# Layer-0 attention's opening: weights waited for in three groups, most of x loaded last, clearing split over two engines, GpSimd's opening jobs reordered

## The chip, the cores and the metric

One NeuronCore of a Trainium2 chip runs the whole program in a single launch. The metric is the device time in microseconds, the median of three runs. The engines are TensorE (PE; its weight loads are PEld), VectorE (DVE), ScalarE (ACT), GpSimd (POOL) and SyncE (SP), which here issues the loads.

## What is computed

Four layers of cross-attention and feed-forward run in turn over `x` of 8 x 256 x 256 (batch, tokens, width). The change is in the first of these eight stages, layer 0's attention over a context of the same shape, with 16 heads of 16 columns:

```python
def _L0_xattn_ref(query, key, value, mask, Wq, bq, Wk, bk, Wv, bv, Wo, bo):
    q = _split_heads(query @ Wq + bq)
    k = _split_heads(key @ Wk + bk)
    v = _split_heads(value @ Wv + bv)
    scores = jnp.einsum('bhqd,bhkd->bhqk', q, k) / jnp.sqrt(jnp.float32(DK))
    scores = jnp.where(mask[:, None, :, :] == 0, jnp.float32(-1000000000.0), scores)
    p_attn = jax.nn.softmax(scores, axis=-1)
    x = jnp.einsum('bhqk,bhkd->bhqd', p_attn, v)
    x = x.transpose(0, 2, 1, 3).reshape(query.shape[0], -1, D)
    return x @ Wo + bo
...
x = x + _L0_xattn_ref(_layernorm(x, axis=-1), ctx_1024, ctx_1024, mask_BxSxS2_ik1, ...)
x = x + _L0_ffn_ref(_layernorm(x, axis=-1), ...)
```

The other seven stages (a ternary feed-forward, an attention with memory, a feed-forward with mixed weights, a gated attention, two routed mixtures, a bidirectional attention) are untouched.

## The kernel before

`x` stays on the chip for all stages as 16 tiles of 128 tokens, two per batch. Each stage is a function with one instruction stream per engine, written out by hand; streams meet only at semaphores, and a barrier of all engines ends the stage. `stage_l0_attention` runs over 8 batches; each has 8 units of two heads, so 64 units in all.

Numbers that enter products in full precision are split into a high part (ScalarE copies it, rounded) and a low part (VectorE subtracts), and a product of two split operands is three matmuls per block of 128 rows (`product_split`, L137 to L139). So `wk`, `wq` and `wv` are split once at the start, the context by GpSimd (`split_context`, L265 and L267), the turned `xn` by ScalarE and VectorE, and the values by GpSimd into a cleared buffer `v` (`split_v`, L274 and L280). `v` has two halves, for even and odd batches; only the columns of a head are written, the rest has to be zero, and so GpSimd clears both halves first (L297, 128x4096 numbers each).

Work outside the units is a list of jobs. The opening does six for batch 0, in the order `FIRST`: `turn` (the transposed `xn`), key and query projections `kq` 0 and 1, the values `v`, then `kq` 2 and 3. TensorE does each job's products, ScalarE its `high_job`, VectorE its `low_job`. Scores of units 0 and 1 follow `kq` 0, those of unit 2 follow `kq` 1. Then comes the loop over units: TensorE turns the probabilities (`turn(U)`, L539), multiplies them with the values of the unit before (L552), makes the scores of unit U + 3 (L525) and perhaps a job for the next batch. For the turn of a unit, VectorE has taken the row maximum (`row_max`, L354), ScalarE the exponentials with their sums (`exp`, L449), VectorE the reciprocals (`invert_sums`, L362), and GpSimd has multiplied (`normalize`, L291). After it ScalarE copies the turned block (`high_probsT`, L456) and VectorE subtracts (`low_probsT`, L366).

SyncE issues the loads in program order: the first two tiles of x, the context of batch 0, eight small and large weights, the mask, the other 14 tiles of x (`x_loaded`), `wo` in eight pieces of 16 partitions, the zero-fill of the 5 MB scratch array `x_sorted` in HBM, and then, behind waits, the context and mask of the next batch. All weights, `wo` among them, count on one semaphore `w_loaded`, and ScalarE, VectorE and GpSimd's `add_bo` wait for its full count.

GpSimd's opening is `rstd(0)` (the reciprocal deviation of batch 0's layer norm, L113), `split_context(0)`, the two clearings, `rstd(1)`, `split_v(0)`, `normalize(0)`, then the loop over units. VectorE's opening is batch 0's norm (`norm_statistics`, L93 to L101; `norm_apply`, L107), the low parts of `wk` and `wq` (L391), low job 0, that of `wv`, the mask (`lower`), low jobs 1 to 5 with the row maxima of units 0 to 2, then batch 1's statistics and norm, and `invert_sums(0)`. TensorE's first `turn` waits for `normalize(0)` and for all six low jobs, since it reuses their banks.

## Time and profile before

| | |
|---|---|
| median of 3 runs | 2539.43 us (2532.69, 2539.43, 2540.09) |
| the profiled execution's own time | 2527.54 us |
| its span, first to last instruction | 2525.8 us |
| mean granted TensorE clock | 0.902 |
| busy: PE, DVE, ACT, POOL | 81%, 60%, 45%, 35% |
| PE busy in tenths, first six slices of 63 us | 3 8 9 8 9 4 |
| granted clock in tenths, the same slices | 8 9 9 9 9 8 |
| end of layer-0 attention's last VectorE instruction | 356.6 us |

The page divides the span into 40 slices of 63 us. The attention of layer 0 covers the first five and most of the sixth; the first slice holds the opening, and TensorE is busy in three tenths of it. DMA is busy for half of that slice (175 GB/s) and nearly idle in the four after it. The sections of the page on the costliest lines are of little use for a change to the opening, because its instructions run once; what matters there has to be read from the timeline and the waits.

### The profile page before, as it was taken

Reading aid. Unit: us, or ns where it says so; the run is one execution under the profiler, and the core shown is the slowest. Engines: PE = TensorE matmul, PEld = TensorE weight load, DVE = VectorE, ACT = ScalarE, POOL = GpSimd, SP = SyncE. Lnnn points to the kernel's source line nnn. Section 1 sums busy time; section 2 is a strip of 40 time slices with the busy share of each in tenths; the row PEclk is TensorE's granted clock in tenths of the full one; section 3 lists DMA queues with packets and bytes.
Section 4 is the critical chain, followed back from the end, with each engine's and each line's share of the span. In section 5 each row is a group of like instructions: output and inputs, shape, how many; then the busy total and the mean of one; then the engine's idle time right before and its main releaser. Section 6 shows DMA issues by size and latency. Waiting matters only on the chain. (4 is left out here: it accounts for less than half of the span.)

```text
span 2525.8 us, 37688 instructions
## 1 busy us (share of the span) xinstructions
PE 2036.9 (81%) x12717; PEld 1718.4 (68%) x12724; DVE 1511.9 (60%) x3422; ACT 1127.5 (45%) x2503; POOL 894.6 (35%) x678
## 2 busy tenths in 40 slices
PE   3898944549999899999699989679978979835990
PEld 3787842237777677777588867568978968733880
DVE  4988857747888887777553126644434454463552
ACT  2777734436777667777313533113322322211550
POOL 3666522344455444444200000253244240035414
PEclk8999985769999999999899999779999989956995
DMA  5000010020000000000152010022222130003423
GB/s 175 14 18 14 6 44 0 0 82 5 9 5 9 22 5 10 5 9 1 37 189 82 0 42 17 36 103 106 76 76 108 46 101 34 17 34 107 150 66 108
DMA packets 57890, 124.24 MB, mean 49 GB/s; under 512 B 10860, under 2 KB 36477, under 8 KB 54534
## 3 DMA queue, kind: packets, MB, share of 16 engines
q1 hardware_dynamic: 30566, 86.25, 9.8%
q10 hardware_dynamic: 21024, 19.15, 2.4%
q0 software_dynamic: 6144, 16.79, 2.1%
q8 instruction: 96, 1.57, 0.3%
q14 instruction: 60, 0.49, 0.1%
HBM read 96.46 MB, written 25.69 MB: 48 GB/s over the span
## 5 line engine op out<-in xcount | busy, mean ns | idle before, releaser
L937 POOL TENSOR_TENSOR c_probs<-c_probs,c_rsums 128x1024 f32<-128x1024 f32 x128 | 242.3, 1894 | 259.3 <-DVE c_rsums L1023 259.3
L113 POOL TENSOR_TENSOR rstd<-var,minus_half 128x2 f32<-128x2 f32 (+2 forms) x46 | 41.4, 899 | 563.7 <-DVE var L101 563.7
L1027 DVE TENSOR_TENSOR c_probsT<-bank,c_probsT 128x1024 fp32r<-128x1024 f32 x128 | 156.0, 1219 | 137.8 <-ACT c_probsT L1143 137.4
L1138 ACT ACTIVATE c_probs<-bank,c_negmax 128x512 f32<-128x512 f32 x256 | 174.5, 685 | 44.9 <-DVE c_negmax L1019 44.2
L1143 ACT ACTIVATE c_probsT<-bank 128x1024 fp32r<-128x1024 f32 x128 | 131.3, 1026 | 82.9 <-PE bank L1277 82.9
L1019 DVE TENSOR_REDUCE c_negmax<-bank 128x2 f32<-128x1024 f32 x128 | 155.9, 1218 | 3.0 <-PE bank L1268 1.1
L291 POOL TENSOR_TENSOR a_probs<-a_probs,a_rsums 128x1024 f32<-128x1024 f32 x64 | 121.7, 1902 | 100.4 <-DVE a_rsums L362 100.4
L1292 PE MATMUL bank<-c_probsT,c_v 128*128 128x256 f32 x1024 | 141.2, 292 | 9.7 <-DVE c_probsT L1027 3.9
L1277 PE MATMUL bank<-ident,c_probs 128*128 128x128 f32 x1024 | 136.5, 277 | 15.2 <-POOL c_probs L937 8.0
L1292 PEld LDWEIGHTS bank<-c_probsT,c_v 128*128 128x128 f32 x1024 | 129.3, 194 | 20.2 <-issue 11.9
L1277 PEld LDWEIGHTS bank<-ident,c_probs 128*128 128x128 f32 x1024 | 114.1, 142 | 32.5 <-issue 20.0
L449 ACT ACTIVATE a_probs<-a_sm,a_negmax 128x256 f32<-128x256 f32 x256 | 126.4, 498 | 0.0
L1268 PE MATMUL bank<-c_k,c_q 64*128 64x512 f32 x768 | 124.4, 428 | 1.5 <-DVE c_k L986 1.5
L2241 DVE TENSOR_TENSOR f_h<-bank,f_act_out 128x512 f32<-128x512 f32 x54 | 37.3, 691 | 135.6 <-PE bank L139 135.6
L137 PE MATMUL bank<-f_w_split,f_xT 128*128 x228 | 90.7, 398 | 20.4 <-POOL f_w_split L2085 20.4
L539 PE MATMUL bank<-ident,a_probs 128*128 128x128 f32 x512 | 72.7, 289 | 36.0 <-POOL a_probs L291 30.6
L366 DVE TENSOR_TENSOR a_probsT<-bank,a_probsT 128x1024 fp32r<-128x1024 f32 x64 | 78.0, 1218 | 35.4 <-ACT a_probsT L456 35.3
L2457 PE MATMUL bank<-f_w_split,f_hT 128*128 (+1 forms) x324 | 96.1, 297 | 2.2 <-DVE f_hT L2263 2.2
L2083 POOL CAST f_w_split<-f_w_stage 128x4352 fp32r<-128x4352 f32 x9 | 34.4, 3822 | 178.9 <-PE bank L2459 175.1
L456 ACT ACTIVATE a_probsT<-bank 128x1024 fp32r<-128x1024 f32 x64 | 65.7, 1026 | 69.7 <-PE bank L539 68.7
L354 DVE CUSTOM_DVE_ANT_0 a_sm<-bank,a_lowered 128x256 f32<-128x256 f32 x256 | 92.6, 417 | 3.0 <-PE bank L525 2.8
L539 PEld LDWEIGHTS bank<-ident,a_probs 128*128 128x128 f32 x512 | 60.8, 148 | 42.7 <-POOL a_probs L291 38.4
(484 smaller groups left out, 6099.5 us busy)
## 6 DMA issues: line engine op xcount, KB each, us to landing
f_w_stage<-in_L_w SPq DMA_DIRECT2D x9, 2176.0 KB, 7.9
d_pieces<-in_L_tw SPq DMA_DIRECT2D x32, 512.0 KB, 4.5
h_w_stage<-in_L_w SPq DMA_DIRECT2D x8, 1024.0 KB, 5.2
x_sorted<-zero SPq DMA_DIRECT2D x1, 4992.0 KB, 21.2
y_sorted<-h_y ACTq DMA_DIRECT2D x39, 128.0 KB, 1.7
y_sorted<-f_y ACTq DMA_DIRECT2D x38, 128.0 KB, 1.7
h_xs<-x_sorted ACTq DMA_DIRECT2D x35, 128.0 KB, 2.1
f_xs<-x_sorted ACTq DMA_DIRECT2D x34, 128.0 KB, 2.0
```

Of the source, the lines that this page charges most:

```text
L291: pool.tensor_tensor(both, both, rsums[:, U % 4].rearrange("p a t -> p (a t)").unsqueeze(2).to_broadcast([P, 2 * TPB, S]), ALU.mult).then_ ...
L449: act.activation(probs[:, U % NB, a, t], sm[:, U % 3, a, t], ACT.Exp, bias=negmax[:, U % 4, a, t:t + 1], accum_out=sums[:, U % 4, a, t:t + ...
L539: ins = pe.transpose(turned_p[:, a, at:at + P], probs[:, U % NB, a, t, c * P:(c + 1) * P], sh.ident[:])
L937: pool.tensor_tensor(probs[:, U % NB], probs[:, U % NB], rsums[:, U % 4].unsqueeze(2).to_broadcast([P, 2, SK]), ALU.mult)\
L1019: dve.tensor_reduce(negmax[:, U % 4], s_p[U % 2], AX.X, ALU.max, negate=True).then_inc(max_ready, 1)
L1027: dve.tensor_tensor(probsT[:, :, 1, U % TPB], turned_p, probsT[:, :, 0, U % TPB].bitcast(F32), ALU.subtract)\
L1138: act.activation(probs[:, U % NB, par], s_p[U % 2][:, par], ACT.Exp, bias=negmax[:, U % 4, par:par + 1], accum_out=sums[:, U % 4, par:par ...
L1143: act.activation(probsT[:, :, 0, U % TPB], turned_p, ACT.Copy).then_inc(probsT_high, 1)
L1268: ins = pe.matmul(s_p[U % 2][:, par], q[rows, a, m, t * P:(t + 1) * P], k[rows, b, m], start=(n == 0), stop=(n == 2))
L1277: ins = pe.transpose(turned_p[:, par, c * P:(c + 1) * P], probs[:, U % NB, par, c * P:(c + 1) * P], sh.ident[:])
L1292: ins = pe.matmul(values_p[:, par * S:(par + 1) * S], v[:, i % 2, kt, 2 * m + par], probsT[:, par, hl, :, kt * P:(kt + 1) * P], start=(kt ...
L2457: pe.matmul(out, high, w_out(n, c, 0), start=(c == 0), stop=False)
```

## The change

The weights count on three semaphores: `kq_loaded` (wk, wq, bq, bk, low_rows), `wv_loaded` (wv, bv) and `wo_loaded` (bo and wo). SyncE issues them in this order, the mask between the first and the second, the bulk of x between the second and the third. ScalarE and VectorE wait for the first group before they split `wk` and `wq`, and ScalarE for the second before `wv`; `add_bo` and TensorE's out jobs wait for the third. VectorE clears the half of `v` for even batches ahead of everything, GpSimd the other half ahead of `rstd(0)`. GpSimd then does `rstd(0)`, `split_context(0)`, `normalize(0)`, `split_v(0)`, `rstd(1)`. VectorE does `invert_sums(0)` behind the row maximum of unit 2, and batch 1's statistics behind low job 3 (the value job), where it waits for the bulk of x; `norm_apply(1)` stays behind low job 5. On ScalarE, `exp(0)` stands behind high job 2 instead of 3; high job 3 is the value job, for which ScalarE does nothing, so that its instructions stand as before.

```diff
@@ -186,20 +186,19 @@
         sm, rowmax = sb("sm", [P, 3, 2, TPB, S]), sb("rowmax", [P, 2, 2, TPB])
         negmax, sums, rsums = sb("negmax", [P, 4, 2, TPB]), sb("sums", [P, 4, 2, TPB]), sb("rsums", [P, 4, 2, TPB])
         attT = sb("attT", [P, M0, S])
-        (w_loaded, w_high, w_ready, bias_ready, v_cleared, first_x_loaded, x_loaded, ctx_loaded, mask_loaded, lowered_ready,
+        (kq_loaded, wv_loaded, wo_loaded, w_high, w_ready, bias_ready, v_cleared, first_x_loaded, x_loaded, ctx_loaded, mask_loaded, lowered_ready,
          ctx_high, ctx_ready, stats, stats_ready, rstd_ready, xn_ready, job_ps, job_high, q_bias_ready, job_ready, v_high, v_ready,
          s_ps, s_read, max_ready, exp_ready, rsums_ready, probs_ready, probsT_ps, probsT_high, probsT_ready, values_ps, att_ready,
          bo_added, x_done) = semaphores(
-            nc, ctx, "a", "w_loaded w_high w_ready bias_ready v_cleared first_x_loaded x_loaded ctx_loaded mask_loaded lowered_ready "
+            nc, ctx, "a", "kq_loaded wv_loaded wo_loaded w_high w_ready bias_ready v_cleared first_x_loaded x_loaded ctx_loaded mask_loaded lowered_ready "
             "ctx_high ctx_ready stats stats_ready rstd_ready xn_ready job_ps job_high q_bias_ready job_ready v_high v_ready "
             "s_ps s_read max_ready exp_ready rsums_ready probs_ready probsT_ps probsT_high probsT_ready values_ps att_ready "
             "bo_added x_done")
         bank, psum = sh.bank, sh.psum
         s_p, turned_p, values_p = [psum[:, 0:2], psum[:, 2:4]], psum[:, 4:6], bank[6]
-        WEIGHTS = [(wk, "L0_wk"), (wq, "L0_wq"), (wv, "L0_wv"), (bq, "L0_bq"), (bk, "L0_bk"), (bv, "L0_bv"), (bo, "L0_bo"),
-                   (low_rows, "L0_low_rows")]
+        KQ = [(wk, "L0_wk"), (wq, "L0_wq"), (bq, "L0_bq"), (bk, "L0_bk"), (low_rows, "L0_low_rows")]
+        V = [(wv, "L0_wv"), (bv, "L0_bv")]
         HALVES = 2 * P // PAD0
-        LOADS = 16 * (len(WEIGHTS) + HALVES)
 
         FIRST = [("turn", 0, 4), ("kq", 0, 7), ("kq", 1, 5), ("v", 0, 6), ("kq", 2, 4), ("kq", 3, 7)]
         SCORES_AFTER = {1: [0, 1], 2: [2]}
@@ -239,12 +238,15 @@
             x = tiles(sh.X[:], NT)
             sp.dma_start(x[:, 0:TPB], d["x"][:, 0:TPB]).then_inc(first_x_loaded, 16)
             sp.dma_start(ctxT[:], d["ctxT"][:, 0:KD, :]).then_inc(ctx_loaded, 16)
-            for dst, name in WEIGHTS:
-                sp.dma_start(dst[:], d[name]).then_inc(w_loaded, 16)
+            for dst, name in KQ:
+                sp.dma_start(dst[:], d[name]).then_inc(kq_loaded, 16)
             sp.dma_start(mask[:], d["mask"][:, 0:TPB, :]).then_inc(mask_loaded, 16)
+            for dst, name in V:
+                sp.dma_start(dst[:], d[name]).then_inc(wv_loaded, 16)
             sp.dma_start(x[:, TPB:NT], d["x"][:, TPB:NT]).then_inc(x_loaded, 16)
+            sp.dma_start(bo[:], d["L0_bo"]).then_inc(wo_loaded, 16)
             for n in range(HALVES):
-                sp.dma_start(wo[n * DK0:(n + 1) * DK0], d["L0_wo"][n // 2 * PAD0:n // 2 * PAD0 + DK0]).then_inc(w_loaded, 16)
+                sp.dma_start(wo[n * DK0:(n + 1) * DK0], d["L0_wo"][n // 2 * PAD0:n // 2 * PAD0 + DK0]).then_inc(wo_loaded, 16)
             sp.dma_start(sh.x_sorted.rearrange("(i p) d -> p i d", p=P), sh.zero[:].unsqueeze(1).to_broadcast([P, MAX_TILES, D]))\
               .then_inc(sh.zeroed, 16)
             for b in range(1, B):
@@ -282,7 +284,7 @@
 
             def add_bo(b):
                 pool.wait_ge(xn_ready, b + 1)
-                pool.wait_ge(w_loaded, LOADS)
+                pool.wait_ge(wo_loaded, 16 * (HALVES + 1))
                 pool.tensor_tensor(tiles(x_batch(sh, b)), tiles(x_batch(sh, b)), over_tiles(bo[:]), ALU.add).then_inc(bo_added, 1)
 
             def normalize(U):
@@ -291,14 +293,13 @@
                 pool.tensor_tensor(both, both, rsums[:, U % 4].rearrange("p a t -> p (a t)").unsqueeze(2).to_broadcast([P, 2 * TPB, S]),
                                    ALU.mult).then_inc(probs_ready, 1)
 
+            pool.memset(v[:, 1].bitcast(F32), 0.0).then_inc(v_cleared, 1)
             rstd(0)
             split_context(0)
-            for b in range(2):
-                pool.memset(v[:, b].bitcast(F32), 0.0).then_inc(v_cleared, 1)
-            rstd(1)
+            normalize(0)
             pool.wait_ge(v_cleared, 2)
             split_v(0)
-            normalize(0)
+            rstd(1)
             for U in range(UNITS):
                 i, u = divmod(U, NU)
                 if U + 1 < UNITS:
@@ -381,10 +382,11 @@
                     dve.wait_ge(job_ps, 1 + job_of["turn", 0, b - 1])
                 layernorm_apply(dve, sh, lambda t: x_tile(sh, b * TPB + t), xn, rstd_ready, xn_ready, b)
 
+            dve.memset(v[:, 0].bitcast(F32), 0.0).then_inc(v_cleared, 1)
             dve.wait_ge(first_x_loaded, 16)
             norm_statistics(0)
             norm_apply(0)
-            dve.wait_ge(w_loaded, LOADS)
+            dve.wait_ge(kq_loaded, 16 * len(KQ))
             dve.tensor_scalar(bqs[:], bq[:], DK0 ** -0.5, None, ALU.mult).then_inc(bias_ready, 1)
             for n, (w, w_split) in enumerate(((wk, wk_split), (wq, wq_split))):
                 dve.wait_ge(w_high, n + 1)
@@ -400,10 +402,12 @@
                 low_job(n)
                 for U in SCORES_AFTER.get(n, []):
                     row_max(U)
-            dve.wait_ge(x_loaded, 16)
-            norm_statistics(1)
+                if n == 2:
+                    invert_sums(0)
+                if n == 3:
+                    dve.wait_ge(x_loaded, 16)
+                    norm_statistics(1)
             norm_apply(1)
-            invert_sums(0)
             for U in range(UNITS + 1):
                 i, u = divmod(U, NU)
                 if U + 1 < UNITS:
@@ -456,17 +460,18 @@
                 act.activation(probsT[:, U % 2, 0].rearrange("p a k s -> p (a k s)"), turned_p.rearrange("p a n -> p (a n)"), ACT.Copy)\
                    .then_inc(probsT_high, 1)
 
-            act.wait_ge(w_loaded, LOADS)
+            act.wait_ge(kq_loaded, 16 * len(KQ))
             act.activation(wk_split[:, 0], wk[:], ACT.Copy).then_inc(w_high, 1)
             act.activation(wq_split[:, 0], wq[:], ACT.Copy).then_inc(w_high, 1)
             high_job(0)
+            act.wait_ge(wv_loaded, 16 * len(V))
             for c in range(KD):
                 ins = act.activation(wv_split[:, 0, c].rearrange("p (h e) -> p h e", h=H), own(wv[:, c]), ACT.Copy)
             ins.then_inc(w_high, 1)
             act.wait_ge(bias_ready, 1)
             for n in range(1, len(FIRST)):
                 high_job(n)
-                if n == 3:
+                if n == 2:
                     exp(0)
             exp(1)
             for U in range(UNITS + 1):
@@ -491,6 +496,7 @@
                     pe.wait_ge(xn_ready, b + 1)
                     ins = transpose_batch(pe, sh, ps, xn)
                 elif kind == "out":
+                    pe.wait_ge(wo_loaded, 16 * (HALVES + 1))
                     pe.wait_ge(att_ready, 2 * b + 2)
                     for t in range(TPB):
                         ins = product(pe, ps[:, t * D:(t + 1) * D], [attT[:, m, t * P:(t + 1) * P] for m in range(M0)],
```

On GpSimd, the opening of the stage stood like this before (`rstd` is L113, L265 and L267 split the context, L274 and L280 the values, L291 is `normalize`):

```order
L113 ISA
L113 TENSOR_TENSOR rstd<-var,minus_half 128x2
L265 CAST a_ctx_split<-a_ctxT 128x512
L267 TENSOR_TENSOR a_ctx_split<-a_ctxT,a_ctx_split 128x512
L297 MEMSET a_v 128x4096 x2
L113 TENSOR_TENSOR rstd<-var,minus_half 128x2
L274 CAST a_v<-a_v_full 128x4x16 x8
L280 TENSOR_TENSOR a_v<-a_v_full,a_v 128x4x16 x8
L291 TENSOR_TENSOR a_probs<-a_probs,a_rsums 128x1024 x2
```

and stands like this with the change, where the same lines are L267 and L269, L276 and L282, L293:

```order
L296 MEMSET a_v 128x4096
L113 ISA
L113 TENSOR_TENSOR rstd<-var,minus_half 128x2
L267 CAST a_ctx_split<-a_ctxT 128x512
L269 TENSOR_TENSOR a_ctx_split<-a_ctxT,a_ctx_split 128x512
L293 TENSOR_TENSOR a_probs<-a_probs,a_rsums 128x1024
L276 CAST a_v<-a_v_full 128x4x16 x8
L282 TENSOR_TENSOR a_v<-a_v_full,a_v 128x4x16 x8
L113 TENSOR_TENSOR rstd<-var,minus_half 128x2
L293 TENSOR_TENSOR a_probs<-a_probs,a_rsums 128x1024
```

One of the two clearings has left GpSimd and the other stands ahead of `rstd(0)`; the first `normalize` has moved ahead of `split_v(0)`, and the second `rstd` behind it.

On SyncE, the loads behind those of x's first tiles and the context stood like this before:

```order
L243 DMA a_wk<-in_L_wk 128x1024
L243 DMA a_wq<-in_L_wq 128x1024
L243 DMA a_wv<-in_L_wv 128x1024
L243 DMA a_bq<-in_L_bq 128x4
L243 DMA a_bk<-in_L_bk 128x4
L243 DMA a_bv<-in_L_bv 128x512
L243 DMA a_bo<-in_L_bo 128x256
L243 DMA a_low_rows<-in_L_low_rows 128x1
L244 DMA a_mask<-in_mask 128x512
L245 DMA X<-in_x 128x3584
L247 DMA a_wo<-in_L_wo 16x1024 x8
L248 DMA x_sorted<-zero 128x39x256
```

and with the change like this:

```order
L242 DMA a_wk<-in_L_wk 128x1024
L242 DMA a_wq<-in_L_wq 128x1024
L242 DMA a_bq<-in_L_bq 128x4
L242 DMA a_bk<-in_L_bk 128x4
L242 DMA a_low_rows<-in_L_low_rows 128x1
L243 DMA a_mask<-in_mask 128x512
L245 DMA a_wv<-in_L_wv 128x1024
L245 DMA a_bv<-in_L_bv 128x512
L246 DMA X<-in_x 128x3584
L247 DMA a_bo<-in_L_bo 128x256
L249 DMA a_wo<-in_L_wo 16x1024 x8
L250 DMA x_sorted<-zero 128x39x256
```

The value weights and their bias have moved behind the mask, `bo` behind x; the zero-fill keeps its place at the end.

## Rows read from the trace of the kernel before

**Rows 1.** Waits, 0 to 60 us: engine, line, waited for: total us, times, longest

```profile
ACT a_wk_split L460 <- DMA a_wo<-in_L_wo: 17.7, 1, 17.7
...
PE bank L539 <- POOL a_probs L291: 10.0, 1, 10.0
```

**Rows 2.** Timeline, opening: start us, us, engine line operation [idle before <-releaser]

```profile
8.78 8.93 DVE L107 TENSOR_SCALAR a_xn<-X,mv,rstd 128x256 f32<-128x256 f32 x2 [0.85 <-POOL rstd L113]
...
22.18 1.06 ACT L460 ACTIVATE a_wk_split<-a_wk 128x1024 fp32r<-128x1024 f32 x1 [17.67 <-DMA a_wo<-in_L_wo]
...
26.38 0.55 PE L137 MATMUL bank<-a_ctx_split,a_wk_split 128*128 128x256 f32 x1 [7.50 <-DVE a_xnT L332]
```

**Rows 3.** Timeline of GpSimd, 8 to 56 us

```profile
8.72 0.60 POOL L265 CAST a_ctx_split<-a_ctxT 128x512 fp32r<-128x512 f32 x1
...
10.60 6.96 POOL L297 MEMSET a_v<- 128x4096 f32 x2
47.84 0.70 POOL L113 TENSOR_TENSOR rstd<-var,minus_half 128x2 f32<-128x2 f32 x1 [30.27 <-DVE var L101]
48.50 1.69 POOL L274 CAST a_v<-a_v_full 128x64 fp32r<-128x64 f32 x8
...
52.47 3.75 POOL L291 TENSOR_TENSOR a_probs<-a_probs,a_rsums 128x1024 f32<-128x1024 f32 x2
```

**Rows 4.** Timeline: the turns of units 0, 1, 63, and ScalarE's first copy

```profile
54.42 1.97 PE L539 MATMUL bank<-ident,a_probs 128*128 128x128 f32 x8 [9.97 <-POOL a_probs L291]
...
56.43 1.02 ACT L456 ACTIVATE a_probsT<-bank 128x1024 fp32r<-128x1024 f32 x1 [9.15 <-PE bank L539]
...
58.86 1.94 PE L539 MATMUL bank<-ident,a_probs 128*128 128x128 f32 x8 [0.27 <-DVE a_probsT L366]
...
346.69 1.07 PE L539 MATMUL bank<-ident,a_probs 128*128 128x128 f32 x8 [0.76 <-DVE a_probsT L366]
```

**Rows 5.** Timeline of VectorE: ends of row_max(2), value job, idle, last job

```profile
40.01 0.17 DVE L358 TENSOR_SCALAR a_negmax<-a_rowmax 128x4 f32<-128x4 f32 x1
41.07 0.69 DVE L324 TENSOR_TENSOR a_v_full<-bank,a_bv 128x512 f32<-128x512 f32 x1 [0.90 <-PE bank L139]
43.94 0.41 DVE L336 TENSOR_SCALAR a_q_bias<-a_q_high,a_low_rows,a_bqs 128x256 f32<-128x256 f32 x1 [2.18 <-ACT a_q_high L441]
...
46.08 0.41 DVE L340 SCALAR_TENSOR_TENSOR a_qT<-bank,a_q_bias 128x256 fp32r<-128x256 f32 x1
```

**Rows 6.** DMA issues of 0 to 14 us: KB each, median us from issue to landing

```profile
X<-in_x SPq DMA_DIRECT2D x1, 1792.0 KB, 11.1
...
X<-in_x SPq DMA_DIRECT2D x1, 256.0 KB, 3.3
...
a_mask<-in_mask SPq DMA_DIRECT2D x1, 256.0 KB, 6.1
```

**Rows 7.** Lines L691 and L701, ns min/median/max: VectorE over 128x4096

```profile
L691 DVE TENSOR_REDUCE b_wsum<-b_w x1: 4420/4420/4420, 368.2 to 368.2; 128x2 f32<-128x4096 f32 x1
...
L701 DVE TENSOR_SCALAR b_w<-b_w x1: 2294/2294/2294, 376.3 to 376.3; 128x4096 f32<-128x4096 f32 x1
```

**Rows 8.** Stretches of 4 us: length, busy PE, PEld, DVE, ACT, POOL; PEclk, DMA share, GB/s

```profile
4.00:8.00 4.00, 0.00 (x0) 0.00 (x0) 1.17 (x5) 0.51 (x1) 0.00 (x0) 1.00 0.89 245
8.00:12.00 4.00, 0.00 (x0) 0.00 (x0) 3.22 (x2) 0.00 (x0) 3.90 (x4) 1.00 1.00 376
```

**Rows 9.** Timeline of SyncE's issues, 0 to 15 us

```profile
3.22 0.39 SPq L240 DMA_DIRECT2D X<-in_x  x1
...
8.91 0.43 SPq L244 DMA_DIRECT2D a_mask<-in_mask  x1
...
14.04 15.83 SPq L252 DMA_DIRECT2D a_ctxT<-in_ctxT  x1
```

**Rows 10.** Tile a_ctxT, 0 to 25 us: its two loads

```profile
DMA to landing us min/median/max: 3.6/12.5/21.4
```

**Rows 11.** Stretch 54 to 63 us, same columns as Rows 8

```profile
54.00:63.00 9.00, 8.31 (x42) 7.16 (x44) 4.53 (x13) 5.63 (x16) 5.94 (x5) 0.52 0.11 31
```

## The prediction

> **What bounds the kernel now.** I read the page's slices first, then the waits of the first 60 us, then the timeline of each engine there. TensorE is the busy engine of the whole kernel, but the change touches only layer 0's opening, where TensorE mostly stands. Two waits make up that idleness [rows 1]. The first holds ScalarE until a DMA of `wo` lands, though ScalarE wants `wk`: every weight shares one semaphore. The second holds TensorE's first `turn` for GpSimd's `normalize(0)`.
>
> *First gate.* `xn` is finished at 17.7, `turn` follows it without waiting for weights, and ScalarE starts on them at 22.18; the first key/query product starts at 26.38, so gate to product is 4.20 us [rows 2]. VectorE's second `xn` instruction is inside a row of 8.93 us for two, while GpSimd runs its context split and both clearings until 17.56 [rows 3]; VectorE ends 0.15 us behind them. I read this as VectorE being held, not computing.
>
> *Second gate.* GpSimd finished clearing at 17.56 and idled 30 us behind `rstd(1)`, which needs statistics that VectorE makes only after its last opening job. Then come `rstd(1)`, `split_v(0)` and `normalize(0)` in that order, from 47.84 on [rows 3]. TensorE's `turn(0)` starts at 54.42 [rows 4], yet VectorE's last opening job ended at 46.08 + 0.41 = 46.49 [rows 5]. That is 7.93 us.
>
> **The change, part by part.**
>
> *Clearing shared.* GpSimd clears one half (6.96 / 2 = 3.5 us), VectorE the other, both from about 3.2, before x arrives at 3.2 + 3.3 = 6.5 [rows 6, 9] (3.2 is SyncE's first issue, an estimate for the other engines). No row shows VectorE clearing. On the same 128x4096 elements it takes 2.29 us (scalar operation) to 4.42 (reduction) [rows 7]. I take 4.4: GpSimd's clearing, the nearest operation, is not nearer to the low end, and the high end is the careful one. So VectorE is free at 7.6 and statistics start 1.1 us later than now. The Trainium skill, page "VectorE: DVE Perf Modes", section "Zero memsets can be issued as uint32 (trn2)", says that a memset takes a cycle per element; 4,096 of them at the 0.96 GHz that the page "SBUF — State Buffer" gives are 4.3 us (an estimate), which would leave the sum as it is.
>
> *The xn chain.* Now `rstd(0)` is followed by the split's two instructions and then the clearing; the split takes 8.72 to 10.60 = 1.9 us [rows 3]. Moved 1.1 us later, it runs from 9.8 to 11.7, and there GpSimd stops, so VectorE's `xn` should end at about 11.8 instead of 17.71: 5.9 us earlier. That shortens the end only if weights come too.
>
> *Weights in three groups.* The key/query group (wk, wq, bq, bk, low_rows) stands behind x's first tiles and the context: 256 + 256 + 512 + 512 KB = 1.57 MB and some KB. The DMA engines moved 245 GB/s in 4 to 8 and 376 in 8 to 12 [rows 8]: 0.98 MB by 8.0, so 1.57 by 9.6. What lands trails what was moved: by 1.1 us for x's first 0.26 MB (moved by 5.4, landed 6.5); by 2.4 us for the mask, which lands at 8.91 + 6.1 = 15.05 [rows 9, 6], at 2.75 MB of the queue, reached at 12.6 by the next stretch's rate (an estimate). Between them I take 1.9: the group lands at 11.5. Bounds: 10.5 and 15.05, the latter because the mask is behind this group in both orders. VectorE is free at 11.8, and ScalarE's copy of `wk` (1.06 us, [rows 2]) comes before VectorE's subtraction anyway, so the gate decides: product at 11.5 + 4.2 = 15.7 instead of 26.38, **10.7 us earlier**. Free with it: ScalarE's new wait for wv and bv (2.6 MB, so before the mask's old 15.05) stands before its copies of `wv`; those fed the value job, 12 us behind the first product, so 4 us of lateness would be hidden. What waits behind it on ScalarE is the first `kT` copy, 3.0 us after the product starts (19 us).
>
> *The bulk of x last, and statistics earlier.* VectorE now waits for x between value job and third key/query job, at 41.76 - 10.7 = 31.1. x was issued right behind the mask, at 9.4, and landed 11.1 later, at 20.5 [rows 6]; it is issued as early as before, so the wait costs nothing. Its ceiling is the landing of the context's refill, which stands behind it and the zero-fill in the queue, 14.04 + 21.4 = 35.4 [rows 9, 10]: 4.3 us. The statistics themselves (46.49 to the 47.84 of `rstd(1)`, 1.4 us) fit in VectorE's idle 2.2 us there [rows 5].
>
> *GpSimd's new order.* `invert_sums(0)` comes after `row_max(2)`, which ends at 40.2 [rows 5], so at 29.6; `normalize(0)` 29.6 to 31.5 (half of the 3.75 row). `split_v(0)` needs the value job, 41.76 - 10.7 = 31.1, and takes 52.47 - 48.50 = 4.0: to 35.5. `rstd(1)` 0.7: to 36.2. `turn(0)` then waits for neither but for VectorE's last job, 46.49 - 10.7 = 35.8 [rows 5]: it starts at 35.9 instead of 54.42. Second gate: **7.8 of its 7.93 us** go. What is late next: VectorE must pass `norm_apply(1)` (36.2 to 37.0) and `invert_sums(1)` before `low_probsT(0)`, but the latter needs ScalarE's copy of the turned block, at 35.9 + 1.97 + 1.0 = 38.9 [rows 4]. `normalize(1)` ends at 39.1, and `turn(1)` now comes 4.44 us behind `turn(0)` [rows 4], so at 40.3. Covered by 1.2 us. The second `split_context` falls at 39.1, and its data land at that 35.4: 3.7 us of cover. If that went, it would hold `normalize(2)`, one for one.
>
> *Removed waits at `wo`, `bo`.* TensorE's first out job runs far behind their landing at 22. Zero.
>
> From `turn(1)` on, 62 units follow at 4.64 us each [rows 4], with unchanged order and inputs, and the stage ends in a barrier, so the lead stays. Sum: 10.7 + 7.8 = **18.5 us**. The profiled execution took 2527.54 us (span 2525.8): 2509.0. It lies 11.9 under the median of the runs, 2539.43, against which I forecast 2539.4 - 18.5 = **2521**.
>
> **The rivals.**
>
> *A: the clearings exclude each other.* VectorE's hold at 8.78 shows that the two engines can exclude each other for whole instructions. Were VectorE's clearing held the same way, it would end at 3.2 + 3.5 + 4.4 = 11.1, `xn` at 15.3 and, with the bias (0.2), two subtractions and `xnT` (the gate's 4.20 less the first copy's 1.06: 3.1), the product would start at 18.6: 2.9 us of the gain lost, **2524**. Against it: a clearing reads nothing, unlike the held instruction. The Trainium skill, page "SBUF — State Buffer", section "Who interferes with whom", says that the shared port pair is an exclusive lock, taken by VectorE's two-port modes, and that an instruction with at most one SBUF input outside them does not contend. The held row agrees with the lock (17.71 against 17.56); for a clearing on VectorE no run here shows anything yet.
>
> *B: the weights land late.* If the rings serve the later transfers alongside, the first group lands at the mask's 15.05 and the product starts at 19.3: gain 14.9, **2525**. For it: the lag grew from 1.1 to 2.4 us along the queue.
>
> *C: the clock keeps its higher level.* The granted clock was 0.52 in 54 to 63 [rows 11], the 1.2 GHz level, after TensorE had stood 10 us. With no such pause `turn(0)` may take 1.07 us instead of 1.97 [rows 4]; `normalize(1)` at 39.1 then limits it to about 0.9: **2520**.
>
> *D, slower: the clock falls inside the units.* A turn of eight took 1.97 us there, 1.07 late in the stage [rows 4]; TensorE is busy nine tenths of a unit, so a unit goes from 4.64 to 0.9 x 4.64 x 1.8 = 7.5, 2.9 more. It eats the gain from the seventh such unit on, and nine or more beyond those of now end over 0.3% slower: at twelve, 35 - 18.5 = 16.5 more, **2556**. For it: an opening with other pauses leads to other clock phases. Against: pauses in the units stay as they are.
>
> *E: it does not do what it says*: the lead is absorbed by the refill of the context and mask (SyncE is held 15.83 us at 14.04 [rows 9]). If these landed with 10 us more delay, 6 us are lost: **2527**.
>
> **How the numbers follow.** Forecast 0.64, A 0.12, B 0.11, C 0.07, E 0.03, D 0.03. Runs of one kernel spread by 7.4 us (2532.69 to 2540.09), so 0.3%, 7.6 us, is about what can be told from no change. Low end: weights at 10.5 make VectorE decide, 0.6 more, and the clock's 0.9: 20 us; less the 7.4 of spread: 2512. High end: B's 2525 and some 5 us of spread, since the median of now lies near its upper end: 2530. Faster by over 0.3% needs a gain of 7.6: all but D, less one in twenty for spread: 0.93; same 0.05; slower 0.02.
>
> **What would show it.** ScalarE's first copy near 11.5 and the first product near 15.7; `xn` within half a microsecond of GpSimd's split's end; GpSimd's `normalize` before its `split_v`, and TensorE's idle time before its first `turn` down from 10 us to some 2, ended by VectorE. `turn(1)` at 40.3, and stage end near 338 instead of 356.6. Wrong it would be if the clearings stood one behind the other, if the product started after 19, or if `turn(1)` led by 18 and the stage's end did not.

## The result, and the profile after

The changed kernel took 2520.89 us (median of 7 runs, 2519.5 to 2528.44); the kernel before, in runs beside it, 2539.43 (7 runs, 2528.99 to 2541.1). The ratio is 0.9942 with a 95% interval of 0.9924 to 0.9959, so between 10 and 19 us faster; the medians are 18.5 us apart.

| | before | changed |
|---|---|---|
| the profiled execution's own time | 2527.54 us | 2519.5 us |
| its span | 2525.8 us | 2517.5 us |
| end of VectorE's second `xn` instruction (batch 0) | 17.71 | 11.71 |
| ScalarE starts on `wk` (the gate) | 22.18 | 12.40 |
| first key/query product | 26.38 | 16.60 |
| `turn(0)` starts | 54.42 | 37.02 |
| `turn(1)` starts | 58.86 | 40.56 |
| end of layer-0 attention (VectorE) | 356.64 | 333.29 |

Timeline of the changed kernel, the first gate (start us, us, engine, line, operation, in brackets the idle time before it and what ended it), which answers to [rows 2, 3]:

```profile
3.23 3.51 POOL L296 MEMSET a_v<- 128x4096 f32 x1 [0.89 <-POOL ident L160]
...
4.16 3.47 DVE L385 MEMSET a_v<- 128x4096 f32 x1 [4.16 <-PEq L56]
...
7.55 0.69 DVE L93 BATCH_NORM_STATS2 bn<-X 128x6 f32<-128x256 f32 x2
...
9.68 2.03 DVE L107 TENSOR_SCALAR a_xn<-X,mv,rstd 128x256 f32<-128x256 f32 x2 [0.85 <-POOL rstd L113]
...
10.30 1.26 POOL L269 TENSOR_TENSOR a_ctx_split<-a_ctxT,a_ctx_split 128x512 fp32r<-128x512 f32 x1
...
12.40 1.06 ACT L464 ACTIVATE a_wk_split<-a_wk 128x1024 fp32r<-128x1024 f32 x1 [7.89 <-DMA a_low_rows<-in_L_low_rows]
...
16.60 0.55 PE L137 MATMUL bank<-a_ctx_split,a_wk_split 128*128 128x256 f32 x1 [3.72 <-DVE a_xnT L333]
```

The two clearings overlap. VectorE's statistics follow its own at once, and its two `xn` instructions take 2.03 us instead of 8.93; they end at 11.71, 0.15 us behind GpSimd's context split (10.30 + 1.26), as they ended 0.15 us behind the clearings before. The gate opens on a DMA of its own group.

The same timeline at the second gate, which answers to [rows 3, 4, 5]:

```profile
30.58 1.89 POOL L293 TENSOR_TENSOR a_probs<-a_probs,a_rsums 128x1024 f32<-128x1024 f32 x1 [19.02 <-DVE a_rsums L363]
...
32.42 1.48 POOL L276 CAST a_v<-a_v_full 128x64 fp32r<-128x64 f32 x8
...
33.98 2.35 POOL L282 TENSOR_TENSOR a_v<-a_v_full,a_v 128x64 fp32r<-128x64 f32 x8
...
36.29 0.70 POOL L113 TENSOR_TENSOR rstd<-var,minus_half 128x2 f32<-128x2 f32 x1
...
36.47 0.41 DVE L341 SCALAR_TENSOR_TENSOR a_qT<-bank,a_q_bias 128x256 fp32r<-128x256 f32 x1
...
37.02 1.07 PE L545 MATMUL bank<-ident,a_probs 128*128 128x128 f32 x8 [2.31 <-DVE a_qT L341]
...
38.01 1.89 POOL L293 TENSOR_TENSOR a_probs<-a_probs,a_rsums 128x1024 f32<-128x1024 f32 x1 [1.02 <-DVE a_rsums L363]
...
40.56 1.07 PE L545 MATMUL bank<-ident,a_probs 128*128 128x128 f32 x8 [1.21 <-DVE a_probsT L367]
```

GpSimd works in the new order, and TensorE's idle time before `turn(0)` is 2.31 us, ended by VectorE's last opening job, not 9.97 ended by GpSimd.

The lead is 18.3 us at `turn(1)`, 23.35 at the end of the stage, and 8.3 at the end of the profiled execution. So the profile and the medians seem to tell different stories, and the code between those points is the same. Where the 15 us went is read by stage. The largest piece is the attention of layer 3 (640 matmuls, ahead of the last mixture). The columns are the stretch, its length, busy time and instructions of PE, PEld, DVE, ACT and POOL, the granted clock, the DMA share and GB/s. Before:

```profile
2073.20:2209.70 136.50, 121.12 (x640) 103.51 (x640) 60.72 (x196) 29.50 (x75) 3.45 (x5) 0.94 0.10 35
```

and in the changed kernel:

```profile
2052.00:2199.30 147.30, 132.01 (x640) 111.36 (x640) 60.79 (x196) 29.50 (x75) 3.44 (x5) 0.87 0.10 32
```

The same instructions took 10.8 us longer at a granted clock of 0.87 instead of 0.94. The gated attention of layer 2 (1483.3 to 1615.7 before) took 3.5 us longer at 0.91 instead of 0.95, and the last mixture 2.1 longer at 0.73 instead of 0.75; the other stages gave 1.4 back. Whether the change does this is a question of its own; a second trace of the kernel before answers it below.

### The profile page after: what moved, and what is told of

Same layout as the page of the kernel before. It is cut to its first block and busy times, and to the rows that moved or that the text cites. A ratio compares the mean times of both kernels' runs of the same rounds, so it can differ in the third digit from the quotient of the medians.

```text
span 2517.5 us, 37695 instructions
## 1 busy us (share of the span) xinstructions
PE 2056.7 (82%) x12724; PEld 1730.7 (69%) x12724; DVE 1509.9 (60%) x3423; ACT 1127.6 (45%) x2503; POOL 891.2 (35%) x677
## 3 DMA queue, kind: packets, MB, share of 16 engines
q8 instruction: 96, 1.57, 0.3%
## 5 line engine op out<-in xcount | busy, mean ns | idle before, releaser
L113 POOL TENSOR_TENSOR rstd<-var,minus_half 128x2 f32<-128x2 f32 (+2 forms) x46 | 41.4, 899 | 538.1 <-DVE var L101 538.1
L293 POOL TENSOR_TENSOR a_probs<-a_probs,a_rsums 128x1024 f32<-128x1024 f32 x64 | 121.8, 1903 | 113.0 <-DVE a_rsums L363 113.0
L137 PE MATMUL bank<-f_w_split,f_xT 128*128 x228 | 90.5, 397 | 21.4 <-POOL f_w_split L2091 21.4
L138 PE MATMUL bank<-f_w_split,f_xT 128*128 x228 | 87.7, 385 | 0.0
```

What stands on the lines that cost most here:

```text
L137: pe.matmul(out, lhsT[k][0], rhs[k][0], start=(k == 0), stop=False)
L293: pool.tensor_tensor(both, both, rsums[:, U % 4].rearrange("p a t -> p (a t)").unsqueeze(2).to_broadcast([P, 2 * TPB, S]), ALU.mult).then_ ...
```

## Experiments

Two moments tell the opening apart from the clock of the rest: the first key/query product, and `turn(1)`, from where on all kernels do the same work. "Before" is the kernel before, "changed" the one of this change. Rows without a median in the table at the end stand for a single execution, of which only the trace counts.

**Only the groups of weights.** Edit, on the changed kernel:

```diff
-            pool.memset(v[:, 1].bitcast(F32), 0.0).then_inc(v_cleared, 1)
             rstd(0)
             split_context(0)
-            normalize(0)
+            for b in range(2):
+                pool.memset(v[:, b].bitcast(F32), 0.0).then_inc(v_cleared, 1)
+            rstd(1)
             pool.wait_ge(v_cleared, 2)
             split_v(0)
-            rstd(1)
+            normalize(0)
...
-            dve.memset(v[:, 0].bitcast(F32), 0.0).then_inc(v_cleared, 1)
```

and VectorE's statistics and `invert_sums(0)` back behind low job 5.

> The changed kernel with both clearings back on GpSimd behind the context split, and with the old order on GpSimd and VectorE; only the three groups of weights and the order of the loads stay. If VectorE's xn is held by GpSimd's context split and clearings (my reading of the 8.93 us row), xn ends at 17.7 as before and the first key/query product starts at 17.7 + 0.2 + 3.1 = 21.0, 5.4 us before 26.4; turn(1) starts at 53.5. Rival: the clearings hold nothing and the weights alone set the start: product at 16.6 as in the changed kernel, turn(1) at 49.1. Time about 5 us (first reading) or 10 us (rival) under before; by the traces, since 5 us is within what the runs spread.

Measured: product at 20.52, `turn(1)` at 52.86, 6.0 us ahead of the first trace of before. The gate opened at 11.89 and yet the product came 8.6 us behind it: VectorE was not free. Median 2531.32 us against 2538.39, ratio 0.9973 (0.9950 to 0.9996). The first reading holds; it came 0.5 us early because `xn` began at 8.52 in this run instead of 8.78, and because the bias's scaling, 0.2 us in my count, overlaps with its neighbours in the rows (17.36, the first subtraction already at 17.43).

**Only the new order.** Edit, on the kernel before:

```diff
             for b in range(2):
                 pool.memset(v[:, b].bitcast(F32), 0.0).then_inc(v_cleared, 1)
-            rstd(1)
+            normalize(0)
             pool.wait_ge(v_cleared, 2)
             split_v(0)
-            normalize(0)
+            rstd(1)
...
+                if n == 2:
+                    invert_sums(0)
+                if n == 3:
+                    dve.wait_ge(x_loaded, 16)
+                    norm_statistics(1)
-            dve.wait_ge(x_loaded, 16)
-            norm_statistics(1)
             norm_apply(1)
-            invert_sums(0)
```

> The kernel before with only the new order of GpSimd (normalize(0), split_v(0), rstd(1)) and VectorE (invert_sums(0) and batch 1's statistics earlier); one semaphore for all weights and both clearings on GpSimd behind the context split. If the two gates are independent, the first product starts at 26.4 as before, and turn(0) about 0.2 us behind VectorE's last opening job at 46.6, turn(1) at 50.5 to 51.0 instead of 58.9: 8 us. Rival: the second gate is only there because GpSimd starts late for another reason, or VectorE's statistics delay the last jobs: turn(1) moves by less than 5 us.

Timeline of this kernel, TensorE:

```profile
26.59 0.55 PE L137 MATMUL bank<-a_ctx_split,a_wk_split 128*128 128x256 f32 x1 [7.62 <-DVE a_xnT L332]
...
47.03 1.07 PE L541 MATMUL bank<-ident,a_probs 128*128 128x128 f32 x8 [2.36 <-DVE a_qT L340]
...
50.56 1.06 PE L541 MATMUL bank<-ident,a_probs 128*128 128x128 f32 x8 [1.21 <-DVE a_probsT L366]
```

The product is where it was, `turn(1)` 8.3 us earlier (8.5 counted from the product), and the wait before `turn(0)` ends with VectorE. Median 2531.92 us, ratio 0.9975 (0.9959 to 0.9990). The gates are independent.

**All but the sharing of the clearing.** Edit, on the changed kernel:

```diff
-            pool.memset(v[:, 1].bitcast(F32), 0.0).then_inc(v_cleared, 1)
             rstd(0)
             split_context(0)
+            for b in range(2):
+                pool.memset(v[:, b].bitcast(F32), 0.0).then_inc(v_cleared, 1)
             normalize(0)
...
-            dve.memset(v[:, 0].bitcast(F32), 0.0).then_inc(v_cleared, 1)
```

> The changed kernel, but both clearings are on GpSimd behind the context split again. If they hold VectorE's xn, it ends at 17.7 instead of 11.7, the first product starts at 21.0 instead of 16.6, and turn(1) at 45.0 instead of 40.6: the sharing and the early place of the clearings are worth 4.4 us. Rival: no hold, product at 16.6 and turn(1) at 40.6.

Timeline of this kernel:

```profile
8.51 8.92 DVE L107 TENSOR_SCALAR a_xn<-X,mv,rstd 128x256 f32<-128x256 f32 x2 [0.85 <-POOL rstd L113]
...
10.33 6.96 POOL L299 MEMSET a_v<- 128x4096 f32 x2
...
20.51 0.55 PE L137 MATMUL bank<-a_ctx_split,a_wk_split 128*128 128x256 f32 x1 [1.91 <-DVE a_xnT L334]
...
44.31 1.07 PE L545 MATMUL bank<-ident,a_probs 128*128 128x128 f32 x8 [1.21 <-DVE a_probsT L368]
```

The `xn` row is 8.92 us again and ends at 17.43, 0.14 us behind GpSimd's clearings; the weights had been there since 11.86. Product and `turn(1)` are 3.9 and 3.75 us later than with the sharing, and 0.5 and 0.7 us earlier than expected, mostly for the reasons of the first experiment. Median 2524.78 us, ratio 0.9950 (0.9935 to 0.9965). So VectorE's `xn` was held, and this third part counts. The edit moves two things at once, the engine of one clearing and the place of both; a kernel further down separates them. The Trainium skill, page "SBUF — State Buffer", section "Who interferes with whom", calls the port pair of the two engines an exclusive lock that a two-port instruction of VectorE needs; this hold agrees with it. In the kernel before, the hold was that of the second `xn` instruction alone (ns min/median/max of the two):

```profile
L107 DVE TENSOR_SCALAR a_xn<-X,mv,rstd x2: 692/4502/8312, 8.8 to 9.4; 128x256 f32<-128x256 f32 x2
```

It began at 9.4 and took 8.31 us, through the second instruction of the context split and both clearings behind it; VectorE did not get in between them.

**All but the new order.** Edit: GpSimd's `rstd(1)`, `split_v(0)`, `normalize(0)` in the old order, and VectorE's statistics and `invert_sums(0)` where they were before, as in the first experiment; the clearings stay shared.

> The changed kernel with the old order of GpSimd's rstd(1), split_v(0), normalize(0) and of VectorE's statistics and invert_sums(0). If the second gate is this order alone, the first product stays at 16.6 and turn(1) is 32.5 us behind it as before (58.86 - 26.38): 49.1 instead of 40.6. Rival: a part of the 8.5 us belongs to the clearings or the loads, and turn(1) comes at 45 or earlier.

Product at 16.52, `turn(0)` at 44.38 behind 9.96 us of waiting for GpSimd, `turn(1)` at 48.81. The first reading, to 0.3 us.

**VectorE clears both halves.** Edit, on the changed kernel:

```diff
-            pool.memset(v[:, 1].bitcast(F32), 0.0).then_inc(v_cleared, 1)
...
             dve.memset(v[:, 0].bitcast(F32), 0.0).then_inc(v_cleared, 1)
+            dve.memset(v[:, 1].bitcast(F32), 0.0).then_inc(v_cleared, 1)
```

> The changed kernel, but VectorE clears both halves ahead of everything, two equal instructions in a row, and GpSimd none. This measures the price of a clearing on VectorE, of which the changed kernel's row shows 3.47 us from a start at 4.16. If that row is true, the second ends at 11.1, the first product starts at 18.5. If instead a clearing takes the 4.4 us from the common start of the engines (3.2) to its end at 7.6, the second ends at 12.0 and the first product starts at 19.4.

Timeline of this kernel, VectorE:

```profile
4.16 3.47 DVE L384 MEMSET a_v<- 128x4096 f32 x1 [4.16 <-PEq L56]
...
8.44 3.47 DVE L385 MEMSET a_v<- 128x4096 f32 x1 [0.80 <-issue]
...
11.82 0.69 DVE L93 BATCH_NORM_STATS2 bn<-X 128x6 f32<-128x256 f32 x2
```

From start to start it is 8.44 - 4.16 = 4.28 us, though each row says 3.47, and the statistics start at 11.82. The product came at 19.08: nearer to the second reading (19.4); 0.2 us of the rest are the bias's scaling again. `turn(1)` came at 43.03. A clearing on VectorE costs 4.28 us here, and the first one's row is the same with and without a clearing on GpSimd beside it (4.16, 3.47). The page "VectorE: DVE Perf Modes" of the Trainium skill, section "Zero memsets can be issued as uint32 (trn2)", has a cycle per element; at the 0.96 GHz that the Trainium skill's page "SBUF — State Buffer", section "SBUF: two separate sides", gives VectorE's ports, that is 4.27 us for 4,096 elements (an estimate), and the measurement agrees.

**The bulk of x ahead of the weights.** Edit, on the changed kernel:

```diff
+            sp.dma_start(x[:, TPB:NT], d["x"][:, TPB:NT]).then_inc(x_loaded, 16)
             for dst, name in KQ:
...
-            sp.dma_start(x[:, TPB:NT], d["x"][:, TPB:NT]).then_inc(x_loaded, 16)
             sp.dma_start(bo[:], d["L0_bo"]).then_inc(wo_loaded, 16)
```

> The changed kernel with the bulk of x (1792 KB) loaded ahead of the weights. If a group lands when the bytes ahead of it have moved, the gate opens 4.5 us later (1.84 MB at some 0.41 MB per us), at 16.9, and the first product starts at 21.1. Rival: only the grouping of the waits counts, not the place in the queue, since the rings work on several transfers at once: product at 16.6 to 17.5.

ScalarE's row on `wk` in this kernel:

```profile
16.90 1.06 ACT L464 ACTIVATE a_wk_split<-a_wk 128x1024 fp32r<-128x1024 f32 x1 [12.37 <-DMA a_low_rows<-in_L_low_rows]
```

The gate opened at 16.90 and the product started at 21.09, as the first reading had it (to that digit by luck); `turn(1)` came at 46.14. The 1.84 MB that stand ahead in the queue cost 4.5 us. In the kernel before the bulk of x was behind wk and wq, but ahead of `wo`, on which its gate waited.

**The small loads on another queue.** Edit, on the changed kernel:

```diff
-        KQ = [(wk, "L0_wk"), (wq, "L0_wq"), (bq, "L0_bq"), (bk, "L0_bk"), (low_rows, "L0_low_rows")]
+        SMALL = [(bq, "L0_bq"), (bk, "L0_bk"), (low_rows, "L0_low_rows")]
+        KQ = [(wk, "L0_wk"), (wq, "L0_wq")]
...
+            for dst, name in SMALL:
+                act.dma_start(dst[:], d[name]).then_inc(kq_loaded, 16)
-            act.wait_ge(kq_loaded, 16 * len(KQ))
+            act.wait_ge(kq_loaded, 16 * (len(KQ) + len(SMALL)))
```

> The changed kernel, but ScalarE's queue issues bq, bk and low_rows instead of SyncE's, in parallel with SyncE's first issues; they still count on the same semaphore. If the gate waits for these tiny transfers (SyncE issues the last at 6.34, the gate opens at 12.40), it opens at 10.5 to 11, VectorE's xn (11.7) decides and the first product starts at 15.1 to 15.3, turn(1) at 39.2. Rival: the gate waits for the bytes of wk and wq, and the small ones only count last: 12.4 and 16.6 as before.

```profile
4.16 0.45 ACTq L465 DMA_DIRECT2D a_low_rows<-in_L_low_rows  x1
...
12.09 1.06 ACT L467 ACTIVATE a_wk_split<-a_wk 128x1024 fp32r<-128x1024 f32 x1 [6.16 <-DMA a_wq<-in_L_wq]
```

These two rows of its timeline are ScalarE's: the last small load is issued at 4.16 instead of 6.34, and the gate still opens at 12.09, now on wq. The rival holds: a miss. Nor are the 0.3 us to 12.40 a gain that can be told: with the issues in the changed kernel's order the gate opened at 11.86 to 12.81 in six traces. The product came at 16.29, `turn(1)` at 41.36, because this run's first two turns were at the low clock (1.94 us each; granted 0.50 from 38 to 42 us).

**The kernel before once more.**

> The kernel before once more, unchanged, for a second trace. If the later stages vary from run to run with the granted clock alone, the opening repeats to 0.2 us (first product 26.4, turn(1) 58.9), while the eight stages' lengths differ from the first trace by up to 10 us in the stages whose mean granted clock differs; the 136.5 us stage between the third and the last mixtures then may read anything from 136 to 148. Rival: that stage's 147.3 us in the changed kernel comes from the change: it reads 136.5 again within 1 us here.

The stage in question in this second trace:

```profile
2074.30:2221.60 147.30, 132.05 (x640) 111.18 (x640) 60.82 (x196) 29.53 (x75) 3.45 (x5) 0.87 0.10 32
```

It is 147.3 us at 0.87 without any change, so the 10.8 us are the clock's, and it was the first trace of before that was lucky: of the 14 traces of this study, 12 have 145.7 to 147.6 us there at 0.87 to 0.89, and two, before's first and the first of `wk_alone` below, have 136.5 and 136.3 at 0.94. The second trace's span is 2539.3, near the median. One part of the expectation missed: the opening did not repeat to 0.2 us. The gate opened at 23.69 and `turn(1)` came at 60.73, 1.5 and 1.9 us later, so the time at which the full count of weights is in varies by 1.5 us (22.39 in the kernel with only the new order).

**The changed kernel once more.**

> The changed kernel once more, on the chip of the two kernels below and against the same runs of before. If the opening is what changed, turn(1) starts at 40.6 again, 18.3 us ahead of the first trace of before, the stage between turn(1) and its end differs by up to 6 us with the clock, and the median is 18 us under before (ratio 0.993). Rival: the 18.5 us of the medians owed to luck of the clock in few runs: here 10 or less, or 25 or more.

`turn(1)` at 41.85, 1.3 us later than expected, the gate at 12.61, stage end at 337.19. The median is 2520.51 us against 2537.78, ratio 0.9935 (0.9919 to 0.9950): 17.3 us between the medians. Between product and `turn(0)` this trace has 21.5 us instead of 20.4: each product of its value job took 0.41 us, where the first trace has 0.28 for half of them. In the first trace the granted clock is 0.85 in 28 to 30 us and 0.50 in 30 to 32, and there 0.41 us goes with 0.50. In this trace the column reads 1.00 in both stretches in spite of 0.41 us, so the profile does not show what slowed these products.

**wk on its own semaphore, nothing cleared on VectorE.** Edit, on top of the small loads on ScalarE's queue:

```diff
+            sp.dma_start(wk[:], d["L0_wk"]).then_inc(wk_loaded, 16)
+            sp.dma_start(wq[:], d["L0_wq"]).then_inc(kq_loaded, 16)
...
             split_context(0)
+            pool.wait_ge(xn_ready, 1)
+            pool.memset(v[:, 0].bitcast(F32), 0.0).then_inc(v_cleared, 1)
             normalize(0)
...
-            dve.memset(v[:, 0].bitcast(F32), 0.0).then_inc(v_cleared, 1)
...
+            act.wait_ge(wk_loaded, 16)
             act.activation(wk_split[:, 0], wk[:], ACT.Copy).then_inc(w_high, 1)
+            act.wait_ge(kq_loaded, 16 * (1 + len(SMALL)))
```

and VectorE scales the bias behind its two subtractions instead of ahead of them.

> On top of the changed kernel: the small loads on ScalarE's queue, wk on a semaphore of its own ahead of the rest of its group, and GpSimd clears both halves, the second in its idle time behind the end of batch 0's xn, so that VectorE clears nothing. If wq's landing (12.1) is what still gates, ScalarE's copy of wk no longer waits for it: it starts at 10 to 11, VectorE (xn at 11.4 to 11.7) then decides, the first product starts at 15.0 to 15.2 and turn(1) at 39.1: 1.5 us under the changed kernel. Rival: wk lands with wq, and the product starts at 16.3.

Timeline of this kernel:

```profile
8.74 2.03 DVE L107 TENSOR_SCALAR a_xn<-X,mv,rstd 128x256 f32<-128x256 f32 x2 [0.85 <-POOL rstd L113]
...
10.83 3.51 POOL L300 MEMSET a_v<- 128x4096 f32 x1 [0.21 <-DVE a_xn L107]
...
10.87 1.06 ACT L467 ACTIVATE a_wk_split<-a_wk 128x1024 fp32r<-128x1024 f32 x1 [4.96 <-DMA a_wk<-in_L_wk]
...
12.15 1.06 ACT L469 ACTIVATE a_wq_split<-a_wq 128x1024 fp32r<-128x1024 f32 x1 [0.23 <-DMA a_wq<-in_L_wq]
...
15.29 0.55 PE L137 MATMUL bank<-a_ctx_split,a_wk_split 128*128 128x256 f32 x1 [3.34 <-DVE a_xnT L335]
...
39.25 1.06 PE L549 MATMUL bank<-ident,a_probs 128*128 128x128 f32 x8 [1.22 <-DVE a_probsT L369]
```

`xn` ends at 10.77, the copy of `wk` no longer waits for wq, and product and `turn(1)` lead the changed kernel by 1.3 us in both. GpSimd clears both halves here, so what counted in the changed kernel was that no clearing stood between context split and the end of `xn`, not that VectorE took one. Median 2511.33 us, ratio 0.9897 (0.9874 to 0.9919): 9.2 us under the changed kernel beside it, far more than 1.3 to 2.6 us of opening can give. So it was run again:

> wk_alone once more, unchanged. Its median was 9 us under the changed kernel's while its opening leads by 1.3 to 2.6 us only. If the rest was luck of the clock in six runs, this median is 2 us (up to 4) under the changed kernel's 2520.5 and the ratio to before 0.992 to 0.993. Rival: something in wk_alone lets the later stages keep the clock more often: again 0.990, and the stage of 136 or 147 us reads 136.

Median 2517.26 us against 2537.22, ratio 0.9925 (0.9909 to 0.9941), the stage at 147.2 us, `turn(1)` at 39.77. The 9 us did not come again, which speaks for luck of the first six runs, though the two intervals overlap. Both together put it 3 to 9 us under the changed kernel, of which the opening shows 0.8 to 2.6.

**Other jobs into TensorE's waits.** Edit, on top of that kernel:

```diff
-        FIRST = [("turn", 0, 4), ("kq", 0, 7), ("kq", 1, 5), ("v", 0, 6), ("kq", 2, 4), ("kq", 3, 7)]
-        SCORES_AFTER = {1: [0, 1], 2: [2]}
+        FIRST = [("turn", 0, 4), ("kq", 0, 7), ("v", 0, 6), ("kq", 1, 5), ("kq", 2, 4), ("kq", 3, 7)]
+        SCORES_AFTER = {2: [0, 1], 4: [2]}
```

with `exp(0)`, `exp(1)` behind high jobs 3 and 4, `invert_sums(0)` behind low job 4, and `normalize(0)` behind `rstd(1)`.

> On top of wk_alone: TensorE does the value job in the 2.2 us in which it waited for the first kT and qT, and the third key/query job ahead of the scores of unit 2; VectorE, ScalarE and GpSimd follow in this order (exp(0) and exp(1) one job earlier, split_v(0) and rstd(1) ahead of normalize(0)). If the path through the opening is TensorE's chain with two waits of 2.2 us, some 4 us go: turn(0) at 32 to 33 instead of 37.0, turn(1) at 36 to 37 instead of 40.6, and the time is 4 us (with wk_alone's 1.5) under the changed kernel. Rival: VectorE's own chain (three row maxima of 1.5 us, five low jobs, statistics) is the path by then, and turn(1) gains under 1.5 us over wk_alone.

Timeline of this kernel:

```profile
10.70 3.51 POOL L300 MEMSET a_v<- 128x4096 f32 x1 [0.21 <-DVE a_xn L107]
...
12.83 1.40 DVE L394 TENSOR_SCALAR a_bqs<-a_bq 128x4 f32<-128x4 f32 x1
12.90 1.33 DVE L335 TENSOR_TENSOR a_xnT<-bank,a_xnT 128x512 fp32r<-128x512 f32 x1
...
14.40 0.55 PE L137 MATMUL bank<-a_ctx_split,a_wk_split 128*128 128x256 f32 x1 [2.59 <-DVE a_xnT L335]
...
30.65 1.07 PE L550 MATMUL bank<-ident,a_probs 128*128 128x128 f32 x8 [2.20 <-DVE a_qT L343]
...
34.19 1.94 PE L550 MATMUL bank<-ident,a_probs 128*128 128x128 f32 x8 [0.92 <-DVE a_probsT L369]
...
34.84 0.61 POOL L267 CAST a_ctx_split<-a_ctxT 128x512 fp32r<-128x512 f32 x1 [1.63 <-DMA a_ctxT<-in_ctxT]
...
38.91 1.97 PE L550 MATMUL bank<-ident,a_probs 128*128 128x128 f32 x8
```

`turn(1)` at 34.19 is 5.1 us ahead of wk_alone. Of that, 0.9 us is the product's: in this trace ScalarE started on `wk` at 9.14 instead of 10.87, which the edit does not touch. From product to `turn(1)` it is 19.8 us instead of 24.0, so 4.2 are the new order's, where some 4 were expected. The second clearing shows a price here. VectorE's scaling of the bias, 0.16 us in wk_alone, takes 1.40 and ends at 14.23, with GpSimd's clearing (14.21), and the `xnT` that the product needs ends with it. It looks like the hold of `xn` again; no run tests it by itself.

But the median is 2517.59 us, ratio 0.9915 (0.9894 to 0.9935), 2.9 us under the changed kernel's where 4 were expected, and no less than wk_alone's second 2517.26. In the trace the lead is gone at the stage's end, 338.45 against 335.27. Two things stand in the rows. GpSimd now waits 1.63 us for the context's refill (at 34.84). And TensorE's clock had fallen ahead of `turn(1)`, which took 1.94 us (granted 1.00 in 30 to 32 us, 0.63 in 32 to 34); the windows from 34 us:

```profile
34.00:43.00 9.00, 8.81 (x46) 8.17 (x48) 6.20 (x24) 6.29 (x20) 5.89 (x5) 0.51 0.14 46
43.00:50.00 7.00, 7.00 (x66) 6.60 (x63) 5.52 (x22) 4.73 (x15) 5.68 (x15) 1.00 0.05 8
```

The units there ran at 0.51, the 1.2 GHz level, and the stage from `turn(1)` to its end took 304.3 us, where the other 13 traces have 292.7 to 298.7. In the whole stage TensorE was busy for 284.0 us, in wk_alone for 276.4, so slower matmuls can account for most of the 8.2 us that were lost between `turn(1)` and the end. One trace can't say whether the denser opening brings this clock about or had bad luck; that stays open.

| kernel | first product | `turn(1)` | stage end | median, us | ratio |
|---|---|---|---|---|---|
| before | 26.38 | 58.86 | 356.6 | 2539.43 | |
| before, again | 27.88 | 60.73 | 355.7 | | |
| groups only | 20.52 | 52.86 | 349.1 | 2531.32 | 0.9973 |
| order only | 26.59 | 50.56 | 346.4 | 2531.92 | 0.9975 |
| all but the order | 16.52 | 48.81 | 342.2 | | |
| all but the sharing | 20.51 | 44.31 | 343.0 | 2524.78 | 0.9950 |
| VectorE clears both | 19.08 | 43.03 | 339.0 | | |
| bulk of x first | 21.09 | 46.14 | 341.5 | | |
| small loads on ScalarE's queue | 16.29 | 41.36 | 337.1 | | |
| changed | 16.60 | 40.56 | 333.3 | 2520.89 | 0.9942 |
| changed, again | 16.80 | 41.85 | 337.2 | 2520.51 | 0.9935 |
| wk alone | 15.29 | 39.25 | 335.3 | 2511.33 | 0.9897 |
| wk alone, again | 15.79 | 39.77 | 335.2 | 2517.26 | 0.9925 |
| jobs reordered | 14.40 | 34.19 | 338.5 | 2517.59 | 0.9915 |

## Why the prediction was right

The forecast of 2521 us was met by 2520.89, and its cause by the parts: at `turn(1)` the groups are worth 6.0 us (58.86 - 52.86), the order 8.3 (58.86 - 50.56), both together 14.55 (58.86 - 44.31), and the sharing of the clearings 3.75 more (to 40.56). That is the whole 18.3, and the ratios go the same way: 0.27%, 0.25%, 0.50%, and 0.58 to 0.65% with all three. The single figures carry the 1 to 2 us by which one trace of a kernel differs from the next: between the second traces of before and changed the lead is 18.9 (60.73 - 41.85).

- *Clearing shared.* I took 4.4 us for VectorE's; it is 4.28. The clearings did not exclude each other (rival A: no): GpSimd's ran from 3.23 to 6.74, VectorE's to 7.63.
- *The xn chain.* 11.8 forecast, 11.71 measured. The hold was read rightly, and clear_behind shows it. The text gave the 10.7 us to the weights' gate; the runs show that 3.9 of them need the early clearing, since with free weights `xn` decides. The sum is not touched by this, since it had both times, 11.5 and 11.8.
- *Weights in three groups.* This is the term that was mis-sized: the gate opened at 12.40, not 11.5. Windows of the changed kernel that answer to [rows 8]:

```profile
4.00:8.00 4.00, 0.00 (x0) 0.00 (x0) 3.84 (x3) 0.52 (x1) 2.75 (x1) 1.00 0.83 199
8.00:12.00 4.00, 0.23 (x1) 0.23 (x2) 2.68 (x6) 0.00 (x0) 2.56 (x3) 1.00 0.93 320
```

  With 199 and 320 GB/s instead of 245 and 376, 1.57 MB had moved by 10.4, not 9.6, and the landing trails by 2.0 us, as I had put it (1.9). In the second trace (248 and 327 GB/s, so by 9.8) it trails by 2.8. So rate and lag vary by 0.6 and 0.8 us from trace to trace. In the two kernels without an early clearing the gate opened at 11.89 and 11.86, in the four with one and these loads at 12.32 to 12.81; whether clearing delays the loads no run tests. Rival B's 15.05 did not come. The product stood at 16.60 instead of 15.7, 4.20 us behind the gate, as forecast.
- *x last, statistics earlier.* No wait for x showed; statistics ran from 31.62, in VectorE's gap.
- *GpSimd's new order.* `normalize(0)` ran ahead of `split_v(0)`, as forecast. `turn(0)` at 37.02, not 35.9, for the gate's 0.9 us and 0.2 of VectorE's jobs (`q_bias` 0.53 us instead of 0.41 while GpSimd split the values); the wait ended by VectorE, as forecast. `turn(1)` at 40.56 against 40.3.
- *The turn's clock (rival C).* It came true in this trace: `turn(0)` took 1.07 us and `turn(1)` was 3.54 behind it instead of 4.44. Those 0.9 us hid the gate's 0.9. In the second trace of the changed kernel it came true as well, in small_on_act not.
- *The lead stays.* From `turn(1)` the rest was to be equal. It is so on average only: stage end at 333.29 instead of the forecast 338, 5 us by the clock (for the same 2079 matmul records from `turn(1)` on, TensorE was busy for 256.2 us instead of 261.2), and 15 us given back in later stages, again by the clock. For the same reason the 2509.0 that the sum gives for an execution like the profiled one did not come: it took 2519.5, since before's trace had the short stage (136.5 us) and this one the long. The 18.5 us between the medians agree with the opening's 18.3, but the interval of the ratio (10 to 19 us) does not fix them better than that. The agreement to 0.1 us is luck.
- *Rival E's cover.* The refill of the context had 3.7 us of cover in the forecast; the kernel with reordered jobs, 5 us earlier, used it up and waited 1.63 us.

## What to carry to other kernels

A semaphore that counts several loads opens with the last of them: give each its own wait by first use, and queue the loads in that order, since what stands ahead costs its time (1.84 MB cost 4.5 us here). Look for engines held by another's long instruction, not only for waits on semaphores: a row of 8.9 us for two instructions that take 0.74 us together further on (37.10 in the changed kernel) is such a hold, and it becomes the bound as soon as the wait beside it goes. Compare kernels at a point that only the edit moves, and take a second trace of the kernel before; the times of the kernel before ran from 2522.08 to 2545.07 us in 25 executions, a wider spread than this change is worth.
